# Patch embedding of a vision block: token rows at once, with the patches as the stationary operand

### What is the reference?

```python
h = _L0_tok_ref(x, L0_tok_w, L0_tok_b, 16)      # einsum('bsk,ek->bse', patches, w) + b
h = h + _L0_attn_ref(_layernorm(h, axis=-1), ...)
h = h + _L0_ffn_ref(_layernorm(h, axis=-1), ...)
```

### What does the change do?

The operands of the embedding change places: the patches of 98 tokens are the stationary operand and the embedding weights the moving one, so that the result has the tokens on the partitions. A part is now one half of the tokens with all six pieces of the sum, instead of all tokens with half of the pieces. VectorE adds the bias, which has become a broadcast row, on the way from PSUM to `h_all`. ScalarE's two copies and the two transpositions are gone.

```diff
         def _(sp):
             sp.dma_start(wtok_s[:], wtok).then_inc(c_embed, 16)
+            sp.dma_start(tb_s[:], rows[0:1, 4 * D + 2 * NE:].to_broadcast([HALF, 2 * D]).rearrange(
+                "p (c d) -> p c d", c=2)).then_inc(c_embed, 16)
...
-            act.wait_ge(c_embed, 48)
+            act.wait_ge(c_embed, 64)
...
-                    if s == 2 and i0.live:
-                        act.wait_ge(embed_done, i0.n + 1)
-                        wait(act, hrows_done, i0.n)
-                        nc.scalar.activation(hcols[:], ps[:, ROWS, 0:N], ACT.Identity, bias=cols_s[:, 0:1]).then_inc(
-                            hcols_ready, 1)
...
-                    if s == 5 and i0.live:
-                        act.wait_ge(hrows_done, i0.n + 1)
-                        apart(act, it)
-                        nc.scalar.activation(tile_rows(i0.n), ps[0:HALF, ROWS, 0:2 * D].rearrange(
-                            "p (c d) -> p c d", c=2), ACT.Copy).then_inc(h_ready, 1)
...
+                    if s == 2 and i0.live:
+                        dve.wait_ge(embed_done, i0.n + 1)
+                        v.tensor_tensor(tile_rows(i0.n), ps[0:HALF, ROWS, 0:2 * D].rearrange("p (c d) -> p c d", c=2),
+                                        tb_s[:], ALU.add).then_inc(h_ready, 1)
...
-                for k in range(part * NK // 2, (part + 1) * NK // 2):
-                    last_ = mm(ps[:, ROWS, 0:N], wtok_s[:, k], patches[:, img.ring2, k], start=(k == 0),
+                for k in range(NK):
+                    last_ = mm(ps[0:HALF, ROWS, part * D:(part + 1) * D],
+                               patches[:, img.ring2, k, part * HALF:(part + 1) * HALF], wtok_s[:, k], start=(k == 0),
                                stop=(k == NK - 1))
...
-                        freed(pe, (i0, h_ready, i0.n + 1), (i3, max_taken, i3.n + 1), (i7, gate_h_ready, i7.n + 1))
+                        freed(pe, (i3, max_taken, i3.n + 1), (i0, h_ready, i0.n + 1), (i7, gate_h_ready, i7.n + 1))
                         mm(ps[:, ROWS, 0:N], gw1_s[:], xs_cols[:], start=True, stop=True).then_inc(gate1_done, 1)
...
-                        freed(pe, (i0, hcols_ready, i0.n + 1), (i7, gate_h_ready, i7.n + 1))
+                        freed(pe, (i0, h_ready, i0.n + 1), (i7, gate_h_ready, i7.n + 1))
...
-                    if s == 4 and i0.live:
-                        pe.wait_ge(hcols_ready, i0.n + 1)
-                        freed(pe, (i3, max_taken, i3.n + 1))
-                        for c in range(2):
-                            last_ = tr(ps[0:HALF, ROWS, c * D:(c + 1) * D], hcols[:, c * HALF:(c + 1) * HALF], ident[:])
-                        last_.then_inc(hrows_done, 1)
```

More of the change, by code:

```diff
@@ L123, in vit_block @@
         ob_s = sb("ob_s", [HALF, 2, D])
+        tb_s = sb("tb_s", [HALF, 2, D])
         power = sb("power", [HALF, 2])
@@ L155, in vit_block @@
         patches = sb("patches", [P, 2, NK, N])
-        hcols = sb("hcols", [P, N])
         h_all = sb("h_all", [HALF, TILES, D])
@@ L233, in vit_block @@
         edge_T, bias_T, bias_done = sem("edge_T"), sem("bias_T"), sem("bias_done")
-        embed_done, hrows_done, xncols_done = sem("embed_done"), sem("hrows_done"), sem("xncols_done")
+        embed_done, xncols_done = sem("embed_done"), sem("xncols_done")
         q_done, k_done, v_done, s1_done, s2_done, pv_done = (
@@ L239, in vit_block @@
             sem(x) for x in ("max_T", "sums_T", "att_T", "o_done", "xs_T", "gate1_done", "gate2_done", "rank_done"))
-        hcols_ready, h_ready, xncols_ready, q_ready, probs_ready = (
-            sem(x) for x in ("hcols_ready", "h_ready", "xncols_ready", "q_ready", "probs_ready"))
+        h_ready, xncols_ready, q_ready, probs_ready = (
+            sem(x) for x in ("h_ready", "xncols_ready", "q_ready", "probs_ready"))
         sums_ready, att_cols_ready, xs_cols_ready, gate_h_ready = (
@@ L317, in _ @@
                 "p (c e) -> p c e", c=2)).then_inc(c_misc, 16)
-            sp.dma_start(ob_s[:], rows[0:1, 2 * D + 2 * NE:].to_broadcast([HALF, 2 * D]).rearrange(
+            sp.dma_start(ob_s[:], rows[0:1, 2 * D + 2 * NE:4 * D + 2 * NE].to_broadcast([HALF, 2 * D]).rearrange(
                 "p (c d) -> p c d", c=2)).then_inc(c_misc, 16)
@@ L1019, in slot @@
                 if t == 0:
-                    pe.wait_ge(c_embed, 48)
+                    pe.wait_ge(c_embed, 64)
                     embed(i0, 0)
@@ L1224 @@
                      gb1], axis=1)
-    rows = np.concatenate([a["L0_attn_v_b"]] * 2 + [a["L0_ffn_gb2"]] * 2 + [a["L0_attn_o_b"]] * 2)[None]
+    rows = np.concatenate([a["L0_attn_v_b"]] * 2 + [a["L0_ffn_gb2"]] * 2 + [a["L0_attn_o_b"]] * 2 + [a["L0_tok_b"]] * 2)[None]
     ne = a["L0_attn_edge_index"].shape[1]
```

### Where does the old version spend its time?

How to read it: one execution, slowest core, us unless ns; L and a number is a source line. 1 busy time by engine, 2 the same in 40 slices (tenths; PEclk the granted TensorE clock), 3 DMA queues, 4 the chain that set the end, 5 groups by cost and what they waited for, 6 DMA issues and landing times.

```text
span 1292.1 us, 34162 instructions
## 1 busy us (share of the span) xinstructions
PE 1087.8 (84%) x10948; PEld 853.4 (66%) x10948; DVE 811.0 (63%) x3474; ACT 629.2 (49%) x1434; POOL 742.4 (57%) x1312
## 2 busy tenths in 40 slices
PE   4499999999999999999999999998188788888300
PEld 3377777777777777777777777765177677777200
DVE  6556777777777777777777777753433333333387
ACT  1146565656565565656565656533133333333365
POOL 2114666666666666666666666644557777777500
PEclk8599999999999999999999999965599999999755
DMA  3011121212121212121222222000479999998499
GB/s 121 19 57 63 54 77 52 77 52 77 52 77 52 77 52 77 54 75 58 72 59 70 65 64 71 21 14 15 102 192 226 230 228 229 247 230 239 109 286 256
DMA packets 112188, 137.39 MB, mean 106 GB/s; under 512 B 16881, under 2 KB 83389, under 8 KB 112019
## 3 DMA queue, kind: packets, MB, share of 16 engines
q1 hardware_dynamic: 52834, 67.45, 18.0%
q10 hardware_dynamic: 44208, 41.67, 14.6%
q0 software_dynamic: 14976, 26.15, 5.9%
HBM read 101.45 MB, written 34.65 MB: 105 GB/s over the span
## 4 chain that ended last, share of the span: by engine, by line
PE 67%; DMA 16%; issue 7%; POOL 5%; DVE 3%; ACT 1%; SPq 0%; ACTq 0%; POOLq 0%; DVEq 0%
PE ps L1007 16%; PE ps L967 11%; DMA ysort<-patches,dest 9%; PE ps L981 8%; PE ps L1069 4%; PE ps L1135 4%; DMA room<-ysort 3%; PE ps L1047 3%; PE ps L1093 3%; DMA room<-xsort 3%; POOL ysort L463 3%; PE ps L1075 2%; PE ps L1089 2%; PE ps L1115 2%; PE ps L1014 2%
## 5 line engine op out<-in xcount | busy, mean ns | idle before, releaser
L823 DVE TENSOR_REDUCE rowmax<-ps 98x4 f32<-98x784 f32 x256 | 247.8, 968 | 127.6 <-PE ps L1007 123.3
L425 POOL DMA_INDIRECT xsort<-room,pos_i x256 | 253.7, 991 | 97.3 <-issue 97.0
L549 ACT ACTIVATE room<-ps 98x784 f32<-98x784 f32 x256 | 210.8, 824 | 125.6 <-PE ps L1014 125.6
L463 POOL DMA_INDIRECT ysort<-patches,dest x210 | 205.5, 979 | 83.8 <-issue 49.4
L1014 PE MATMUL ps<-qside,kside 18*98 18x196 f32 x2048 | 239.9, 353 | 0.0
L1007 PE MATMUL ps<-kside,qside 18*98 18x196 f32 x2048 | 237.7, 350 | 1.5 <-DVE kside L705 1.4
L1007 PEld LDWEIGHTS ps<-kside,qside 18*98 18x98 f32 x2048 | 151.7, 162 | 39.9 <-issue 27.6
L572 ACT ACTIVATE room<-ps,room 128x256 f32<-128x256 f32 x210 | 88.0, 470 | 183.4 <-PE ps L1155 179.8
L967 PE MATMUL ps<-patches,wtok_s 128*128 128x196 f32 x768 | 161.7, 348 | 9.5 <-DMA ident<-consts_in 9.1
L399 POOL TENSOR_SCALAR shift<-mv 98x2 f32<-98x2 f32 x128 | 30.2, 236 | 231.5 <-DVE mv L683 231.3
L1014 PEld LDWEIGHTS ps<-qside,kside 18*98 18x98 f32 x2048 | 152.9, 163 | 2.1 <-issue 1.6
(11 more groups left out here) (144 smaller groups left out, 2033.9 us busy)
## 6 DMA issues: line engine op xcount, KB each, us to landing
patches<-x_in SPq DMA_DIRECT2D x64, 588.0 KB, 3.9
room<-wexp_in ACTq DMA_DIRECT2D x105, 257.0 KB
room<-xsort SPq DMA_DIRECT2D x105, 132.0 KB
room<-ysort SPq DMA_DIRECT2D x64, 196.0 KB
room<-be_in ACTq DMA_DIRECT2D x105, 64.0 KB
h_out<-room ACTq DMA_DIRECT2D x32, 196.0 KB
xsort<-room,pos_i POOLq DMA_INDIRECT x256
ysort<-patches,dest POOLq DMA_INDIRECT x210
```

What stands on the lines that cost most here:

```text
L425: pool.indirect_dma_start(xsort, bass.IndirectOffsetOnAxis(ap=pos_i[:, i8.ring, j:j + 1], axis=0), xs[:, i8.ring, c, k, :], None).then_inc ...
L463: pool.indirect_dma_start(ysort, bass.IndirectOffsetOnAxis(ap=dest[:, ring, s:s + 1], axis=0), ys[:, ring, s, :], None, bounds_check=2 * N ...
L549: nc.scalar.activation(probs[:, h:h + 2].rearrange("p h c n -> p h (c n)"), ps[0:HALF, S2:S2 + 2, 0:2 * N], ACT.Exp, scale=float(HD) ** -0 ...
L823: v.tensor_reduce(rowmax[:, img.ring2].rearrange("p c h f -> p h c f")[:, 2 * p:2 * p + 2, :, ROW_MAX], ps[0:HALF, S1:S1 + 2, 0:2 * N].rea ...
```

### What were the times without the change?

| | before |
|---|---|
| median of three runs | 1297.7 us (1295.08 to 1301.49) |
| the profiled execution | 1293.92 us, its span 1292.1 us |
| TensorE busy, matmul / weight load | 1087.8 us (84%) / 853.4 us (66%) |
| VectorE, ScalarE, GpSimd busy | 811.0 us, 629.2 us, 742.4 us |
| mean granted clock of TensorE | 0.916 of full speed |

### What did the forecast say?

TensorE was taken to set the pace, busy 399.52 of 400 us; 0.54 us more for products less 0.22 to 0.27 for transpositions, net +0.2 to +0.3 us over about 62 images, gave 1314 us, range 1303 to 1322 us.

### Faster or slower?

The kernel now needs 1.3% more time.

| | before | after |
|---|---|---|
| median | 1299.36 us (1295.08 to 1301.49, 4 runs) | 1315.66 us (1312.6 to 1316.94, 4 runs) |
| ratio to before | | 1.0126, 95% interval 1.0092 to 1.016 |
| span of the profiled execution | 1292.1 us | 1313.4 us |
| ScalarE / VectorE busy | 629.2 / 811.0 us | 590.5 / 840.1 us |
| TensorE matmul instructions | 10948 | 11588 |

The kernel is slower by 16 us, 1.3%. ScalarE was relieved by 39 us, VectorE took over 29 us, and neither is seen in the time.

What follows compares the result with a forecast made beforehand.

Steps and rivals of the forecast that it cites:

- Longer products: Embedding on TensorE: new instructions at 0.11 us each, 2.84 us per image instead of 2.30, so 0.54 us more.
- the start-up of 0.10 us: Embedding halves on TensorE: about 0.1 us beyond the old six instructions, kept in each new half of 1.42 us.
- The late input behind the old second half: Old second embedding half: 0.10 us longer, probably from the next transposition's late input; the longer new half may cover it.
- The transpositions removed: Two transpositions of the columns leave TensorE, at 0.11 us each, giving back 0.22 to 0.27 us per image.
- The sum: Whole change on TensorE: net +0.2 to +0.3 us per image, times about 62, gives 12 to 19 us.
- VectorE's addition: One tile addition goes to VectorE, a quarter of which is free; no time was counted for it.
- The other side: Slot held by the ScalarE copy, transposition, copy round trip; longer products hidden, about 1278 us; chance of faster 0.06.

### Why was the prediction right, with terms that were wrong?

The predicted time (1314 us, 1.3% slower) was met: the kernel went from 1299.36 to 1315.66 us, ratio 1.0126. The main cause is the new form of the products. In the middle of the first stage TensorE sets the pace, and there a slot, the time from one image to the next, grew from 12.83 to 13.19 us. With the six old products of 196 moving columns put back alone, everything else of the change kept, the slot was 12.83 us again and the ratio to the kernel before 0.9975 (0.9944 to 1.0006).

- *Longer products.* The forecast priced the 24 new instructions (128 moving columns, 98 stationary) by the output projection, at 0.11 us each, and gave a half 1.42 us. The halves measured 1.38 and 1.31 us from start to next start. Between 400 and 800 us the starts of these instructions lie 0.109 us apart (median), and 12 x 0.109 = 1.31 us, so that only the first half shows a start-up (0.07 us). The price of an instruction was right; the start-up of 0.10 us, counted for both halves, was too much by 0.13 us in all. The moving columns are what counts: 12 x 196 before, 24 x 128 after, 31% more. The weight loads, twice as many, stay hidden: one that takes 165 ns from start to end is issued every 0.11 us. They could come faster: the gate's instructions, with the same 98 stationary columns and only 8 moving ones, start some 0.087 us apart or less. The loads of products last 190, 165 and 109 ns for 128, 98 and 32 stationary columns, which is 0.84 ns for a column more. The Trainium skill, page "TensorE: Matmul & The Clock Gate", section "LDWEIGHTS (loading the stationary operand)", prices a load by its columns, at 1/1.2 ns each, and not by its rows; for products the trace agrees in the slope, with some 80 ns on top, and in the rows (159 ns for 18 rows of 98 columns, 165 for 128 rows), while the loads of transpositions, 127 and 141 ns for 98 and 128 columns, rise less.
- *The late input behind the old second half.* The forecast put 0.10 us of that half down to it. Six instructions at 0.166 us (median distance of the starts) make 1.00 us, and the half took 1.20, so some 0.2 us were added to it, and the longer new half covers the wait: the weights of the next transposition, that of the attention sums, waited 9.8 us for ScalarE between 400 and 800 us before, and not at all after. The mechanism was right, its size was put at half.
- *The transpositions removed.* This step failed. They were to give back 0.22 to 0.27 us per image and gave nothing: the key product behind them started 1.12 us after the scores before, and 1.12 us after. It cannot start until ScalarE has copied the queries out of the bank that it writes, and that copy stands in ScalarE's program behind one that waits for a later transposition. In the kernel after the copy ended at 517.32 us and the product started at 517.38, in the kernel before at 514.28 and 514.34. With the two transpositions put back, the slot stayed at 13.19 us; with the two copies of ScalarE exchanged, it fell to 12.92 us, and the whole kernel to a ratio of 0.999 to the kernel before (0.9958 to 1.0022). The transpositions had stood in a hole, and the busy time of 399.52 in 400 us could not show it: they themselves filled it.
- *The sum.* Per slot, 0.28 + 0.11 us for the halves, 0.00 for the transpositions, -0.04 for the transpositions of the sums (0.57 to 0.53 us) make 0.35, measured 0.36. The forecast had 0.2 to 0.3, too little, and then counted 62 slots; between the first gate product and the last embedding lie 56, and 56 x 0.36 = 20.2 us, measured 741.3 - 720.8 = 20.5. Before that the start lost 5.0 us, and the slots behind the last embedding gave back 3.9 us. That makes 21 us between the two profiled spans. Between the medians there are 16 us, since the profiled execution of the kernel before was 5 us faster than its median and that of the kernel after was not. So the direction and the main term were right by reasoning, but that 1314 us lies within 2 us of the measured 1315.66 is luck: too little per slot, too many slots and what came at the two ends offset each other.
- *VectorE's addition.* It was to cost nothing, and the old products with the addition kept have the slot of the kernel before.
- *The other side.* A slot held by the round trip through ScalarE's copy, the transposition and the second copy would have become shorter without them; with the old products and none of the three it stayed at 12.83 us. What held step 4 was another ScalarE copy.

Left open is why the start lost 5.0 us and the end gave 3.9 us back; what the granted clock shows of it is told below. With the two transpositions put back alone, the clock from 60 to 80 us was that of the kernel before (0.88), and the start still lost 2.7 us, so the clock there does not account for all of it.

### What carries over to other kernels?

When TensorE's work is moved or taken out, price a group from its start to the next group's start, and then look at what the group behind it waits for: an instruction can fill a hole that another engine makes, and the engine then shows as fully busy although the instruction costs nothing. Before operands are exchanged to save a transposition, weigh it against the moving columns that this adds: here 12 products of 128 columns replaced 6 of 196, which is 24 x 0.109 - 12 x 0.166 = 0.62 us of work per image (0.39 us of it were seen, the rest covered waits and start-ups), while the two transpositions cost 0.16 us even where no hole hid them. If a wait ends with a copy, look at what stands ahead of that copy in its own engine's program: one exchange there, with the new products kept, won the loss back (ratio 0.999 to the kernel before). What the same exchange would do in the kernel before was not run, so it stays open whether the old products with that exchange are faster still.

### What did the runs show of the hardware that was not expected?

In these traces TensorE's clock came back later in the kernels without the two transpositions. These are the windows from 60 to 80 us, when the slots resume after a stretch at half clock (40 to 60 us) in which TensorE was busy for about 8 of 20 us. The columns are busy time and instructions of TensorE's matmuls, its weight loads, VectorE, ScalarE and GpSimd, then granted clock, share and GB/s of the DMA: the kernel before, the kernel after, the old products, and queries first with the transpositions back.

```profile
60.00:80.00 20.00, 19.25 (x171) 14.47 (x170) 10.81 (x21) 7.24 (x16) 4.18 (x10) 0.88 0.20 61
```

```profile
60.00:80.00 20.00, 19.18 (x136) 15.54 (x136) 9.80 (x20) 4.58 (x10) 4.18 (x10) 0.74 0.10 31
```

```profile
60.00:80.00 20.00, 20.00 (x89) 14.91 (x89) 8.94 (x20) 2.97 (x7) 3.46 (x9) 0.50 0.10 31
```

```profile
60.00:80.00 20.00, 19.18 (x182) 15.16 (x183) 11.45 (x23) 5.41 (x12) 4.19 (x10) 0.91 0.20 60
```

The three kernels with the transpositions in the slot (before; after with them put back; the same with the queries copied first) had 0.88, 0.88 and 0.91 there, the three without (after; queries copied first; old products) 0.74, 0.75 and 0.50. The levels are 1.0 (2.4 GHz) and 0.5 (1.2 GHz), so a mean of 0.50 says that the old products without transpositions spent the whole window at the lower one; their first gate product came at 115.8 us, the latest of all, and that of the kernel with 0.91 at 110.3, the second earliest. All six agree in this order of the groups, but each has a single trace, and why the clock rose when it did was not tried. The mean clock of whole runs, which holds the other stages too, does not repeat it: its median was 0.909 in the kernel before beside the experiments, 0.916 in the kernel after and 0.916 with the transpositions put back; only with the queries copied first was it higher with them (0.924) than without (0.915). That the transpositions as such bring the clock back is therefore not shown. The time behind the last embedding differs as well, from 76.1 to 85.2 us, without so clear an order. Where the transpositions were put back with the queries copied first, they made the middle of the stage 9.0 us longer, and 6.6 us of that came back at its two ends (2.9 and 3.7 us): a few microseconds at the two ends of a stage can hide or feign a small difference in its middle, and the length of a slot is the surer measure.
